# Gate logits in two halves, value projections at steps 12 and 13, idle products in the last batch, tables later in the tail

## The chip, the cores and the metric

The kernel runs on one core of one Trainium2 chip (trn2). The metric is the device time of one execution in microseconds (us). TensorE is the matmul engine, VectorE, ScalarE and GpSimd work on elements, SyncE only issues DMAs. In rows of the profile they are PE (PEld: its weight loads), DVE, ACT, POOL and SP.

## What is computed

The reference takes x (8 batches of 512 tokens, width 256) and a context of the same shape. It adds cross attention and then a mixture of experts:

```python
q, k, v = (split_heads(a) for a in (layernorm(x) @ Wq.T, ctx @ Wk.T, ctx @ Wv.T))   # 16 heads of 16
x = x + (softmax(q @ k.T / 4, masked) @ v merged) @ Wo.T
xt = layernorm(x).reshape(4096, 256)
logits = xt @ Wg                                   # 8 experts
gates = softmax(logits); the best two experts of a token, weights w1, w2
pos = place of the token among those of its expert (cumulative sum), kept below C = 2048
h = gelu(xe @ W1[e] + b1[e]);  ye = h @ W2[e] + b2[e]   # 256 -> 1024 -> 256 per expert
x = x + w1 * ye[idx1, pos1] + w2 * ye[idx2, pos2]
```

## The kernel before

Each engine has its own program, written out in order; semaphores tie them together. Nothing is planned at run time.

**Attention.** Eight batches follow each other. `batches` (L321) runs batches 0 and 1, a loop over pairs for 2 to 5, and batches 6 and 7; the kinds are FIRST, MID and LAST, and in the tail TAIL. A batch has 16 steps (`STEPS`): 4 groups of 4 heads by 4 tiles of 128 keys. In one step TensorE computes four transposed score tiles into `psT` (`scores_t`, L523), four score tiles of pairs three ahead into `psMax` (`scores_max`, L507, which serves the maxima) and the values product of the step before into `psO` (`values`, L535). ScalarE turns each `psT` tile into `probs` (L773). VectorE reduces each pair of `psMax` tiles to row maxima (`take_max`, L960).

**The maxima.** For group g, VectorE lays the maxima out in `npad` (`split_max`, L967), TensorE transposes them (job R), ScalarE copies them to `mx` (L797) and then, at four places of this and the next step (`PUT_STEPS`, `PUT_SLOTS`), into rows of `Qs` (`put_max`, L813). `scores_t` of the first step of group g (steps 0, 4, 8, 12) waits for all four copies. R0n, R1, R2 and R3 run in steps 14, 2, 6 and 10.

**The jobs.** All else on TensorE is a list of jobs, `JOBS` (L71): for each step those in its middle and those at its end. All of them write the one bank `psM`, so each waits (`job_rd`) until the one before has been read. A name ends in n for work for the next batch, in p for work for the batch before. T transposes the normalized x, Q, K and V are projections, N transposes attention outputs, M and O are the output projection, U transposes the second normalized rows `h2`, L is the gate logits, P the cumulative sums of the choices. ScalarE reads the results of T, U, R, M, V and part of Q and K; VectorE those of N, O, L, P and the rest.

**VectorE's order.** After O1 it adds x (L1003), takes statistics, and GpSimd makes the inverse root (`inverse_root`, L1423). VectorE then writes the four tiles of `h2` at steps 7 and 8 (`H2_SLOTS`), and U0 follows at the end of step 8. The gate arithmetic stands at fixed slots of steps 10 to 15 (`GATE_SLOTS`).

**GpSimd's order** in batch b (L1528): first norm, half of an expert's W2 split in two parts, the inverse root and the stores of batch b - 1, the other half, and then `routes` and `scatter` of batch b - 1, which wait for job P. In batch 7, `early_gathers` (L1549) stand ahead of `routes`: they fetch the tokens of four expert tiles that are already known. After batch 7 come the inverse root, stores, routes and scatter of the last batch.

**Experts.** 39 tiles of 256 tokens. `first_product` (L684) has 48 matmuls into `psMax`, `second_product` (L701) 48 into `psT`. The first five tiles (`EARLY`) run in the tail, mixed by hand with the last batch's jobs (L722 to L753), while the tables that say which tokens the other tiles have are made: VectorE's `expert_tables` (L1192), three transposes on TensorE (`transpose_tables`, L664), VectorE's `expert_tables_out` (L1259). With these GpSimd gathers for each further tile first the metas (`gather_meta`), then the tokens (`gather_tokens`), and adds the outputs of finished tiles into `out` (`early_add`, `add_outputs`), each pair after the pair before has landed. From tile 5 on, `expert_step` repeats for each tile.

## Time and profile before

| | |
|---|---|
| runs | 1205.5, 1208.85, 1213.83 us; median 1208.85 |
| profiled execution | 1209.45 us |
| its span, first to last instruction | 1207.9 us |
| mean granted TensorE clock | 0.92 of 2.4 GHz |
| busy, share of span | PE 88%, PEld 61%, ACT 64%, DVE 63%, POOL 48% |
| batches 0 to 7 | 74 to 681 us |
| tail, to the first tile's tokens that GpSimd fetches in the steady order | 681 to 809 us |
| expert tiles in steady order | 809 to 1208 us |

Rows of a timeline give start and length in us, the engine, the line of the kernel, the operation, what it writes and reads with their shapes, how many instructions are merged in the row (x), and in brackets how long the engine was idle before and what ended that. A matmul's record is longer than the step to the next one, since they are pipelined: the start of the next row tells when the engine went on. The windows view gives for a stretch its length, the busy us of PE, PEld, DVE, ACT and POOL with their counts, the granted clock (1.00 is 2.4 GHz, 0.50 is 1.2 GHz), the DMA share and GB/s.

### The profile page before, as it was taken

How to read it: one execution, taken by the hardware profiler on the slowest of the kernel's cores; microseconds unless marked ns; L12 is line 12 of the kernel's file. 1: busy time of each engine (PE TensorE's matmuls, PEld its weight loads, DVE VectorE, ACT ScalarE, POOL GpSimd, SP SyncE). 2: the span in 40 equal slices, each digit the busy share in tenths (PEclk: the TensorE clock that was granted, in tenths of full speed). 3: DMA queues.
4: the chain of work that ended last, by engine and by line, in shares of the span. 5: the costliest groups of instructions: out<-in, count | busy, mean ns of one | idle time of the engine just before them, and what ended most of it. 6: DMA issues, size and time to landing. Idle time of an engine off the chain costs nothing.

```text
span 1207.9 us, 23275 instructions
## 1 busy us (share of the span) xinstructions
PE 1064.5 (88%) x7072; PEld 735.8 (61%) x7073; DVE 762.9 (63%) x1465; ACT 767.5 (64%) x1481; POOL 574.2 (48%) x709
## 2 busy tenths in 40 slices
PE   3288899999998999999888888849999999999996
PEld 1133344344443434434333488849999999999996
DVE  2176677777776777777755267525666665666663
ACT  2047867768776776777757555526767667676763
POOL 5104132342623526235245444656776777676652
PEclk9769999998998989989878599979999999999998
DMA  7829195491953918629116844666545432132310
GB/s 207 105 51 151 65 127 174 73 176 54 132 169 67 183 56 121 180 48 182 54 51 239 321 149 106 175 162 170 131 118 131 119 69 38 38 48 39 50 26 1
DMA packets 66009, 137.60 MB, mean 114 GB/s; under 512 B 13220, under 2 KB 31596, under 8 KB 64356
## 3 DMA queue, kind: packets, MB, share of 16 engines
q1 hardware_dynamic: 36900, 81.27, 32.8%
q0 software_dynamic: 28880, 54.23, 17.7%
q8 instruction: 42, 0.69, 0.3%
q10 hardware_dynamic: 144, 1.05, 0.2%
q14 instruction: 43, 0.35, 0.1%
HBM read 75.70 MB, written 37.28 MB: 94 GB/s over the span
## 4 chain that ended last, share of the span: by engine, by line
PE 63%; DVE 10%; issue 7%; ACT 7%; DMA 6%; POOL 4%; DVEq 1%; POOLq 0%; SPq 0%; ACTq 0%
PE psT L711 15%; PE psMax L694 15%; PE psO L542 8%; PE psT L531 7%; PE psM L563 5%; DVE negmax L964 4%; ACT probs L773 3%; PE psMax L517 2%; PE psM L593 2%; PE psM L577 2%; DMA Qs<-zrows 2%; DMA out<-y,early_meta 2%; ACT Qs L813 2%; PE psM L569 1%; PE psO L680 1%
## 5 line engine op out<-in xcount | busy, mean ns | idle before, releaser
L964 DVE TENSOR_REDUCE negmax<-psMax 128x2 f32<-128x1024 f32 x256 | 310.1, 1222 | 114.3 <-PE psMax L517 112.9
L773 ACT ACTIVATE probs<-psT 128x512 f32<-128x512 f32 x512 | 286.7, 600 | 80.5 <-PE psT L531 75.9
L531 PE MATMUL psT<-Qs,Ks 51*128 51x512 f32 x512 | 217.0, 495 | 37.1 <-ACT probs L773 24.1
L694 PE MATMUL psMax<-XT,W1cur 128*128 128x256 f32 x1872 | 234.6, 284 | 2.2 <-DVE W1cur L1294 2.2
L711 PE MATMUL psT<-Ws,hT 128*128 (+1 forms) x1872 | 233.3, 284 | 1.1 <-DVE hT L1302 1.1
L517 PE MATMUL psMax<-Ks,Qs 51*128 51x512 f32 x512 | 211.6, 499 | 23.2 <-DMA Qs<-zrows 18.4
L694 PEld LDWEIGHTS psMax<-XT,W1cur 128*128 128x128 f32 x1872 | 229.8, 190 | 2.6 <-DVE XT L1282 2.5
L890 ACT ACTIVATE hg<-psMax,bcur 128x256 f32<-128x256 f32 x312 | 130.8, 471 | 156.3 <-PE psMax L694 149.5
L711 PEld LDWEIGHTS psT<-Ws,hT 128*128 128x128 f32 x1872 | 226.2, 191 | 1.5 <-DVE hT L1302 1.0
L1302 DVE TENSOR_TENSOR hT<-hg,hT 128x512 fp32r<-128x512 f32 x156 | 104.6, 690 | 137.0 <-ACT hT L883 137.0
L531 PEld LDWEIGHTS psT<-Qs,Ks 51*128 51x128 f32 x512 | 87.4, 200 | 168.8 <-ACT probs L773 115.4
L542 PE MATMUL psO<-probs,V 128*32 128x512 f32 x1024 | 158.5, 695 | 0.1
L1598 POOL DMA_INDIRECT out<-y,meta_in x68 | 112.0, 1647 | 54.7 <-DVE y L1312 39.2
L517 PEld LDWEIGHTS psMax<-Ks,Qs 51*128 51x128 f32 x512 | 84.7, 202 | 29.0 <-issue 20.1
L1423 POOL TENSOR_TENSOR r<-mv,mhalf 128x4 f32<-128x4 f32 x17 | 17.8, 1045 | 174.7 <-DVE mv L958 174.7
L1294 DVE TENSOR_TENSOR W1cur<-Wraw,W1cur 128x512 fp32r<-128x512 f32 x156 | 97.6, 687 | 4.3 <-ACT W1cur L877 2.5
L1581 POOL DMA_INDIRECT meta_in<-table,rowidx x68 | 67.7, 996 | 55.2 <-POOL rowidx L1578 50.9
L883 ACT CAST hT<-hg 128x512 fp32r<-128x512 f32 x156 | 92.8, 622 | 0.0
L877 ACT CAST W1cur<-Wraw 128x512 fp32r (+1 forms) x156 | 85.3, 621 | 3.6 <-issue 2.5
L1591 POOL DMA_INDIRECT X<-h2d,meta_in x68 | 77.0, 1132 | 20.7 <-issue 20.4
L813 ACT CAST Qs<-mx 2x512 fp32r<-2x512 f32 x128 | 78.9, 616 | 3.1
L1496 POOL DMA_INDIRECT table<-meta,ridx x64 | 64.4, 1007 | 23.7 <-issue 17.1
(199 smaller groups left out, 1102.0 us busy)
## 6 DMA issues: line engine op xcount, KB each, us to landing
wparts<-wsplit POOLq DMA_DIRECT2D x16, 1024.0 KB, 5.5
Ws<-wparts SPq DMA_DIRECT2D x32, 512.0 KB, 4.0
Ws<-wparts SPq DMA_DIRECT2D x10, 1024.0 KB, 11.4
raw<-W POOLq DMA_DIRECT2D x16, 512.0 KB, 7.2
Qs<-Qhi SPq DMA_DIRECT2D x32, 256.0 KB
Ks<-Khi SPq DMA_DIRECT2D x32, 256.0 KB
Wraw<-W SPq DMA_DIRECT2D x16, 512.0 KB, 3.3
Wraw<-W SPq DMA_DIRECT2D x5, 1024.0 KB, 5.6
```

The lines of the kernel that those rows point to most:

```text
L517: last = nc.tensor.matmul(psMax[:, 2 * (qt % 2) + par, :], Qs[rows, q, pair, qt * P:(qt + 1) * P].bitcast(F32R), Ks[rows, q, pair, :].bitc ...
L531: nc.tensor.matmul(psT[:, hh % 2, :], Ks[rows, q, 2 * g + hh // 2, kt * P:(kt + 1) * P].bitcast(F32R), Qs[rows, q, 2 * g + hh // 2, :].bit ...
L542: last = nc.tensor.matmul(psO[32 * hh:32 * hh + 32, :], V[:, q, kt, g * G + hh, :], probs[:, j % 2, hh, :], start=(kt == 0), stop=(kt == Q ...
L694: last = nc.tensor.matmul(psMax[:, f // 2, half], W1cur[:, w, k, f * P:(f + 1) * P].bitcast(F32R), XT[:, a, k, :].bitcast(F32R), start=(k ...
L711: last = nc.tensor.matmul(psT[:, c, 0:D], hT[:, a, f, c * P:(c + 1) * P].bitcast(F32R), Ws[:, slots, 1 + w, f * D:(f + 1) * D].bitcast(F32 ...
L773: nc.scalar.activation(probs[:, j % 2, hh, :], psT[:, hh % 2, :], ACT.Exp, scale=SCALE).then_inc(exp_rd, 1)
L813: nc.scalar.copy(Qs[r:r + 2, q, 2 * g + pl, :].bitcast(F32R), mx[m:m + 2, g % 2, :]).then_inc(mput, 1)
L890: nc.scalar.activation(hg[:, f, :], psMax[:, i, f % 2 * WIDE:(f % 2 + 1) * WIDE], ACT.Gelu, bias=bcur[:, u, f:f + 1]).then_inc(h_g, 1)
L964: v.tensor_reduce(both[:, :, QT * (pair % 2) + qt], psMax[:, 2 * (qt % 2):2 * (qt % 2) + 2, :], AX, ALU.max, negate=True).then_inc(max_rd, 1)
L1294: v.tensor_tensor(W1cur[:, 1, :, cols].bitcast(F32R), first_weights(pos, i), W1cur[:, 0, :, cols], ALU.subtract).then_inc(w1_lo, 1)
L1302: v.tensor_tensor(hT[:, 1, 2 * i:2 * i + 2, :].bitcast(F32R), hg[:, 2 * i:2 * i + 2, :], hT[:, 0, 2 * i:2 * i + 2, :], ALU.subtract).then_ ...
L1598: g.indirect_dma_start(out_rows, bass.IndirectOffsetOnAxis(ap=tokens.bitcast(U32), axis=0), y[:, u, c, :], None, compute_op=ALU.add, bound ...
```

## The change

Four edits:
- V0n moves from the end of step 7 to the end of step 12, V1n from the end of step 11 to the middle of step 13.
- The gate logits L are computed in two parts: token tiles 0 and 1 at the end of step 9, tiles 2 and 3 in the middle of step 10, ahead of R3. The job is told as done after the second part. In the tail L stays whole.
- In batch 7, each of the steps 10 to 15 gets a product of `ident` and `wo_sb` (128x512) into a bank of `psMax` that nobody reads any more.
- In the tail, the tables are transposed in the middle of the second product of tile 3 rather than in the middle of its first product, VectorE reads them after all four parts of tile 3's `hT`, and GpSimd gathers the tokens of tile 5 ahead of the second meta of tile 6.

```diff
--- before.py
+++ after.py
@@ -69,8 +69,8 @@
 
 
 JOBS = [(["T0n"], ["T1n"]), (["N3p"], ["Q0n"]), (["R1"], ["K0n"]), (["M1p"], ["K1n"]), ([], ["Q1n"]), (["N0"], ["O0p"]),
-        (["R2"], ["O1p"]), ([], ["V0n"]), ([], ["U0p"]), (["U1p"], ["Lp"]), (["R3"], ["N1"]), (["M0"], ["V1n"]), ([], []),
-        ([], ["N2"]), (["R0n"], []), ([], ["Pp"])]
+        (["R2"], ["O1p"]), ([], []), ([], ["U0p"]), (["U1p"], ["Lp"]), (["R3"], ["N1"]), (["M0"], []), ([], ["V0n"]),
+        (["V1n"], ["N2"]), (["R0n"], []), ([], ["Pp"])]
 AHEAD = ["T0n", "T1n", "Q0n", "K0n", "K1n", "Q1n", "V0n", "V1n", "R0n"]
 
 
@@ -80,6 +80,7 @@
 
 PUT_STEPS = [14, 2, 6, 10]
 PUT_SLOTS = [(0, 2), (0, 3), (1, 1), (1, 2)]
+KEEP_FROM = STEPS - 2 * LEAD
 FIRST, MID, LAST, TAIL = range(4)
 
 
@@ -532,6 +533,12 @@
                                  Ks[rows, q, 2 * g + hh // 2, kt * P:(kt + 1) * P].bitcast(F32R),
                                  Qs[rows, q, 2 * g + hh // 2, :].bitcast(F32R), start=True, stop=True).then_inc(st_mm, 1)
 
+            def keep_busy(j):
+
+                if j == KEEP_FROM:
+                    pe.wait_ge(max_rd, 4 * NP * NB)
+                nc.tensor.matmul(psMax[:, 0, :], ident[:, :], wo_sb[:, :, :], start=True, stop=True)
+
             def values(b, j, q):
 
                 g, kt = j // QT, j % QT
@@ -543,9 +550,10 @@
                                             probs[:, j % 2, hh, :], start=(kt == 0), stop=(kt == QT - 1))
                 last.then_inc(pv_mm, 1)
 
-            def job(b, kind, name, q, n=None):
+            def job(b, kind, name, q, n=None, tiles=range(QT)):
                 n = number(b, kind, name) if n is None else n
-                wait(pe, job_rd, n)
+                if 0 in tiles:
+                    wait(pe, job_rd, n)
                 context = cT[:, 1 - q, :, :]
                 what = name[0]
                 if what == "T":
@@ -599,7 +607,7 @@
                     for i in range(QT):
                         last = nc.tensor.transpose(psM[:, i * P:(i + 1) * P], h2[:, i, k * P:(k + 1) * P], ident[:, :])
                 elif what == "L":
-                    for qt in range(QT):
+                    for qt in tiles:
                         for k in range(KD):
                             last = nc.tensor.matmul(psM[:, qt * E:(qt + 1) * E], h2T[:, k, qt * P:(qt + 1) * P],
                                                     wg_sb[:, k, :], start=(k == 0), stop=(k == KD - 1))
@@ -608,7 +616,8 @@
                     n = 2 * QT * E
                     nc.tensor.matmul(psM[:, 0:n], upper[:, :], choice[:, :, :, :], start=True, stop=True)
                     last = nc.tensor.matmul(psM[:, n:2 * n], ones[:, :], choice[:, :, :, :], start=True, stop=True)
-                last.then_inc(job_mm, 1)
+                if QT - 1 in tiles:
+                    last.then_inc(job_mm, 1)
 
             pe.wait_ge(setup, 1)
             pe.wait_ge(wload, 16 * 6)
@@ -643,8 +652,12 @@
                         values(b, j - 1, q)
                     elif kind != FIRST:
                         values(b - 1, STEPS - 1, 1 - q)
+                    if j > 0 and "Lp" in JOBS[j - 1][1] and "Lp" in names:
+                        job(b, kind, "Lp", q, None, range(2, QT))
                     for name in amid:
                         job(b, kind, name, q)
+                    if j >= KEEP_FROM and kind == LAST:
+                        keep_busy(j)
                     scores_t(b, kind, j, 2, q)
                     if ahead:
                         scores_max(pb, pair % NP, qt + 1, 1, pq)
@@ -652,7 +665,7 @@
                     if ahead:
                         scores_max(pb, pair % NP, qt + 1, 0, pq)
                     for name in after:
-                        job(b, kind, name, q)
+                        job(b, kind, name, q, None, range(2) if name == "Lp" else range(QT))
             pe.wait_ge(b1_done, 1)
             batches(pe, body)
             values(NB - 1, STEPS - 1, 1)
@@ -742,11 +755,11 @@
             first_product(2)
             transpose_tokens(3, 3, 0)
             second_product(2, early_slot(2))
-            first_product(3, range(0, 4))
+            first_product(3)
+            transpose_tokens(4, 0, 1)
+            second_product(3, early_slot(3), range(0, 4))
             transpose_tables()
-            first_product(3, range(4, 8))
-            transpose_tokens(4, 0, 1)
-            second_product(3, early_slot(3))
+            second_product(3, early_slot(3), range(4, 8))
             first_product(4)
             transpose_tokens(5, 1, 1)
             second_product(4, early_slot(4))
@@ -1383,11 +1396,9 @@
             first_weights_low(3)
             expert_tables()
             early_outputs(2, early[2])
-            hidden_low(3, 0)
-            hidden_low(3, 1)
+            for i in range(KF // 2):
+                hidden_low(3, i)
             expert_tables_out()
-            hidden_low(3, 2)
-            hidden_low(3, 3)
             tokens_low(4)
             first_weights_low(4)
             early_outputs(3, early[3])
@@ -1612,9 +1623,9 @@
             pool.wait_ge(x1_st, 32 * NB)
             for c in range(2):
                 gather_meta(5, 1, c)
-            for c in range(2):
-                gather_meta(6, 2, c)
+            gather_meta(6, 2, 0)
             gather_tokens(5, 1, 1)
+            gather_meta(6, 2, 1)
             early_add(0)
             gather_tokens(6, 2, 1)
             for c in range(2):
```

## Rows read from the trace of the kernel before

**Rows 1.** Windows view, batch 2 and expert tiles: busy us (count) per engine, clock, DMA.
```profile
219.70:294.90 75.20, 70.69 (x399) 32.61 (x398) 57.18 (x104) 55.49 (x102) 30.36 (x47) 0.93 0.61 121
809.00:1207.90 398.90, 386.45 (x3245) 386.04 (x3244) 242.58 (x484) 258.13 (x544) 260.89 (x253) 0.98 0.36 76
```

**Rows 2.** Timeline of TensorE, steps 7 to 9, batch 2: start, length, work, [idle before].
```profile
257.21 2.05 PE L569 MATMUL psM<-wv_sb,cT 128*128 128x128 f32 x16
...
262.08 0.63 PE L600 MATMUL psM<-ident,h 128*128 128x128 f32 x4 [0.50 <-DVE h L1027]
```

**Rows 3.** The timeline of VectorE over the same steps.
```profile
254.99 0.69 DVE L1003 TENSOR_TENSOR x<-psM,xR 128x512 f32<-128x512 f32 x1 [0.70 <-PE psM L593]
...
257.16 2.36 DVE L964 TENSOR_REDUCE negmax<-psMax 128x2 f32<-128x1024 f32 x2
...
261.21 0.73 DVE L1027 TENSOR_SCALAR h<-x,mv,r 128x256 f32<-128x256 f32 x2
```

**Rows 4.** The timeline of ScalarE: the last copy of maxima ahead of step 8.
```profile
257.79 0.61 ACT L813 CAST Qs<-mx 2x512 fp32r<-2x512 f32 x1
```

**Rows 5.** The timeline of TensorE, steps 9 to 11 of batch 2.
```profile
265.63 1.95 PE L604 MATMUL psM<-wg_sb,h2T 128*128 128x8 f32 x16
...
268.26 1.93 PE L542 MATMUL psO<-probs,V 128*32 128x512 f32 x8
270.12 1.11 PE L577 MATMUL psM<-ident,npad 128*128 128x128 f32 x4
...
274.19 1.06 PE L542 MATMUL psO<-probs,V 128*32 128x512 f32 x8
```

**Rows 6.** The timeline of TensorE, steps 11 to 12 of batch 2.
```profile
276.52 2.05 PE L569 MATMUL psM<-wv_sb,cT 128*128 128x128 f32 x16
278.50 0.50 PE L531 MATMUL psT<-Qs,Ks 51*128 51x512 f32 x1
```

**Rows 7.** The timeline of ScalarE: the last copy of maxima ahead of step 12.
```profile
277.75 0.61 ACT L813 CAST Qs<-mx 2x512 fp32r<-2x512 f32 x1
```

**Rows 8.** The timeline of TensorE, steps 13 and 14 of batch 2.
```profile
281.74 0.50 PE L531 MATMUL psT<-Qs,Ks 51*128 51x512 f32 x1 [0.54 <-ACT probs L773]
...
287.14 0.65 PE L577 MATMUL psM<-ident,npad 128*128 128x128 f32 x4 [0.31 <-DVE oq L995]
```

**Rows 9.** Windows view of batch 2, around the gate logits and around step 15.
```profile
264.60:268.00 3.40, 3.39 (x28) 2.57 (x26) 1.86 (x5) 1.58 (x3) 1.00 (x3) 1.00 1.03 396
268.00:271.40 3.40, 3.40 (x18) 1.16 (x16) 1.60 (x3) 1.13 (x3) 0.00 (x0) 0.50 0.20 77
288.50:291.90 3.40, 2.16 (x14) 0.76 (x14) 3.08 (x7) 3.30 (x6) 0.00 (x0) 1.00 0.00 0
291.90:298.70 6.80, 6.65 (x26) 3.32 (x28) 3.98 (x11) 4.63 (x9) 2.04 (x9) 0.50 0.00 0
```

**Rows 10.** The timeline of ScalarE in batch 0: last copy of maxima ahead of step 8.
```profile
110.57 0.61 ACT L813 CAST Qs<-mx 2x512 fp32r<-2x512 f32 x1
```

**Rows 11.** The timeline of TensorE in batch 0: the start of step 8.
```profile
112.59 0.50 PE L531 MATMUL psT<-Qs,Ks 51*128 51x512 f32 x1
```

**Rows 12.** Timeline of TensorE, batch 2: four products of 512 columns.
```profile
227.85 1.98 PE L563 MATMUL psM<-xnT,wq_sb 128*128 128x512 f32 x4 [0.21 <-DVE oq L995]
```

**Rows 13.** The timeline of GpSimd, end of batch 7 and start of the tail.
```profile
682.48 0.21 POOL L1474 COPY basis<-count 128x16 f32<-128x16 f32 x1
...
704.37 1.07 POOL L1423 TENSOR_TENSOR r<-mv,mhalf 128x4 f32<-128x4 f32 x1
```

**Rows 14.** The timeline of TensorE in the tail.
```profile
746.16 0.87 PE L669 MATMUL psM<-ident,tab 128*128 128x128 f32 x3 [4.96 <-DVE tab L1257]
...
808.09 1.11 PE L680 MATMUL psO<-ident,X 128*128 128x128 f32 x4 [16.14 <-DMA X<-h2d,meta_in]
```

**Rows 15.** The timeline of GpSimd in the tail.
```profile
753.25 0.57 POOL L1578 COPY rowidx<-rows_i 128x1 int32<-128x1 int32 x1 [9.37 <-DVE ex L1270]
...
762.48 0.96 POOL L1591 DMA_INDIRECT X<-h2d,meta_in  x1 [0.30 <-issue]
```

## The prediction

> **What bounds the kernel now.** I read the windows view first. A steady attention batch lasts 75.2 us with TensorE busy 70.69, and its clock is 0.93; the expert tiles after 809 us keep TensorE busy 386.45 of 398.90 at clock 0.98 [rows 1]. So TensorE is the bound on average, and a step of a batch costs what TensorE does in it, unless another engine's chain is longer there. I then read the timelines of one loop batch (batch 2) around each edit, to see which chain ends last.
>
> At steps 7 and 8, the value product V0 (16 matmuls, 2.0 us) runs at 257.21, yet TensorE then waits 0.50 us for VectorE before U0 at 262.08 [rows 2]. VectorE works from 254.99 (x1 of O1, then its statistics, three maxima reductions and four rows of h2) to 261.94 (261.21 + 0.73) [rows 3]. Those are in a fixed order and start from O1, ahead of V0. A second lock is ScalarE: step 8 may not start before the last copy of maxima, at 257.79 + 0.61 = 258.40 [rows 4].
>
> At steps 11 and 12, V1 runs from 276.52 to 278.50, and step 12 starts at 278.50 [rows 6]. The copy of maxima that step 12 needs ends at 277.75 + 0.61 = 278.36 [rows 7]. V1 is hidden almost wholly under ScalarE's chain from R3 (ends 271.23 [rows 5]) to that copy: 7.1 us.
>
> Steps 12 to 14 have little idle: 0.54 ahead of 281.74 and 0.31 ahead of R0n at 287.14 [rows 8]. From R0n on, ScalarE's copies of maxima set the start of the next batch again, by the same pattern as before step 12.
>
> The clock falls to 0.50 (1.2 of 2.4 GHz) after the stretch with the gate logits, in which TensorE was busy 3.39 of 3.40 us, with 16 matmuls of 8 columns among it, and again after the stretch in step 15, where it was busy 2.16 of 3.40 [rows 5, 9].
>
> **The change, part by part** (mid batch: batches 1 to 6).
>
> V0 leaves step 7: its 2.0 us end before U0's start is decided, so the gain is 0. Were VectorE's chain elastic, at most 2.0. V1 leaves step 11: gain 278.50 - 278.36 = 0.1, at most 2.0 likewise.
>
> V0 at the end of step 12 and V1 inside step 13: 2 x 2.0 = 4.0 us of matmuls, less the idle that they cover, 0.54 + 0.31 = 0.85: +3.1. Nothing else hides them; with none of the idle covered it is 4.0. Each issues 16 weight loads, 16 matmuls and one ScalarE copy of about 0.6 (the size of the copy in [rows 4]), no DMA. V1's copy must be done before N2, and two pairs of scores lie between: I take 0, at most 0.3. SyncE's staging waits count jobs that stay ahead of V0, so its queue does not move.
>
> Gate logits in halves. From the start of L to the end of R3 is now 265.63 to 271.23, 5.6 us. The values product took 1.93 at the low clock and about 1.0 at the high one (0.87 less), R3's transposes 1.11 against 0.65 (0.46 less) [rows 5, 8]; with a little on the scores, 1.5 us go if the clock stays up. But the second half now stands directly ahead of R3, which needs psM: TensorE waits for VectorE's copy. Nearest rows are the waits for VectorE reading psM, 0.21 to 0.50 [rows 2, 8, 12]; I take 0.5, bounds 0.2 and 0.8. Net -1.0, at most -1.3; if the clock falls all the same, +0.5. VectorE's wait for L moves ahead of step 10's first reduction and queues it by some 2 us. Its reader is scores_max of step 11, over 3 us later: 0, at most 1.2 (half of the 2.36 [rows 3]).
>
> So per mid batch +3.1 - 1.0 - 0.1 = +2.0.
>
> A new gap. With V1 gone, TensorE has nothing from about 276.5 to 278.4, 1.9 us, ahead of step 12. In the stretch ahead of the second fall it missed 3.40 - 2.16 = 1.24 us and the clock fell [rows 9]. So I expect a fall after this gap in about half of the batches (not all: a gap can be cut in two by whatever instants the chip judges at). The fall lands on steps 12 and 13, where TensorE is now the bound; its price is the 1.5 us of step 10: +0.75 a batch. Bounds 0 and 1.5. At steps 7 and 8 the new idle falls into two pieces (257.2 to 258.4, about 261 to 262.1), with work between: I take none.
>
> By rule and row the clock differs here. The trace shows a fall after a stretch with no idle at all [rows 9]. The Trainium skill, "TensorE: Matmul & The Clock Gate", section "HAM oscillation — how this bites in real kernels", has long idle gaps between bursts as what throttles; by it neither the halved logits nor the 1.9 us gap would move the clock, which is the second case below.
>
> Batch 0 has no h2 and no L. V0's place there is worth 112.59 - (110.57 + 0.61) = 1.4 [rows 10, 11], V1's 0.1, the new places cost 3.2 to 4.0: +1.7, with the gap's 0.75 +2.5.
>
> Batch 7 has no V jobs. keep_busy adds six products of 128x512, 0.5 us each [rows 12]: 3.0, or 6 at half clock. GpSimd is the cover: it starts the routes of batch 7 at 682.48 with no idle before, so it came from its gathers and not from a wait for Pp, and it goes on to the r of 704.37, which U0 of the tail needs [rows 13]. So both the 3.0 and anything that a kept clock gains in steps 12 to 15 cost and give 0. If TensorE came later to Pp than GpSimd to those routes, the difference would show. The wait on max_rd costs 0: VectorE reads the last maximum before it copies L, and R3 has already waited for that. Behind it is only the third score of step 10.
>
> Tail. The end is fixed by the tokens of tile 7: TensorE waits 16.14 us for them until 808.09 [rows 14], and after that it is full [rows 1]. They hang on GpSimd's queue from 753.25 [rows 15], through the adds of tiles 0 to 4. The tables are ready at about 746.1 [rows 14]. Now they would be transposed after VectorE's output of tile 2 and one hT (some 2 us, operations like the 0.69 of [rows 3]) and 24 products of 398.90 / 3245 = 0.123 us [rows 1]: 746.1 + 2 + 2.95 + 0.87 = 752, and read out some 1.6 later, 753.6 against 753.25. If these products met the low clock, +3. The gather of tile 5's tokens moves ahead of one meta gather (a fourth of 762.48 - 753.25, 2.3 us [rows 15]); it may wait for the metas just issued, and hold the queue: 0 to 2.3, I take 0.5. TensorE gets tile 5 earlier, but waits longer at 808. Tail: +1, bounds 0 and +5.
>
> **Sum:** 6 x 2.0 = 12.0; gaps 6 x 0.75 = 4.5; batch 0 2.5; tail 1.0: +20. The profiled execution took 1209.45 (span 1207.9 and 1.55 around), 0.6 above the median 1208.85. 1209.45 + 20.0 = 1229.5, against the median **1229**.
>
> **Rivals.**
> - *The clock does not answer.* It falls after the logits as now, and not in the gap. For it: the page's rule on the gap. Against: the two stretches in [rows 9]. Per batch 3.1 + 0.5 - 0.1 = 3.5; 21 + 1.7 + 1 = 23.7: 1233. Chance 0.12.
> - *The second fall goes.* V1 and V0 keep TensorE full up to step 14, and the clock holds into the next batch. Of 291.9 to 298.7 [rows 9] the first 2 us are under ScalarE's chain, so at most half of the other 4.7 is gained, 2.0 after rounding down. Against it: the waits of steps 14 and 15, which precede the fall, stay. 1229.5 - 12 = 1217, without gap falls 1212. Chance 0.17.
> - *Faster.* The two chains are elastic: when V0 and V1 leave, U0 and step 12 come 2.0 earlier each. Place: the releases at 262.08 and 278.50. For it: TensorE is busy 94% of a batch, so removed work should count. Against: VectorE is busy without a break up to 261.94, and the copy ends 0.14 before step 12. It turns the sign once the two places give back over 2.8 (2.0 + 0.75 + the 0.1) of the 4.0. In full: 2.0 - 3.9 = -1.9 a batch, -11.4, batch 0 about -0.8, tail +1: 1198; with the second fall gone too, 1186. Chance 0.08.
> - *The change does not do what it says in batch 7 and the tail:* the idle products meet the low clock and push Pp past GpSimd's gathers (up to 3), and the tables come 3 later: 1235. Chance 0.08.
>
> My own forecast has 0.55.
>
> **The numbers.** Bounds of the likeliest case: gaps 0 or full (4.5 either way), the L wait 0.3 x 6 = 2, tail -1 to +4: 1220 to 1240. Reaching down to the second fall gone and up to the tail's mishap, the range is 1212 to 1241. About 1% (12 us) is what a measurement can tell from no change. Faster by more: 0.07, the elastic chains in full. Within: 0.21, most of the second case and a little of my own. Slower: 0.72.
>
> **What would show it.** In the changed kernel's profile: TensorE idle for about 1.2 and 0.9 us around step 8, and U0 still about 7.1 us after x1 of O1 (V0 for nothing); 1.9 us idle before step 12, released by a Qs copy; from the start of step 12 to R0n some 11.7 us against 8.6 now; clock 1.00 over step 10 in batches 1 to 6, with a wait of 0.5 ahead of R3; in part of the batches a fall in step 12 or 13; batches of some 78 us; clock up in batch 7's steps 12 to 15 but r of the tail no earlier; tile 7's tokens about 1 us later relative to U0 of the tail. I am wrong if U0 or step 12 move with V0 and V1, or if the clock now holds over steps 15 and 0.

## The result and the profile after

The changed kernel was timed twice. First: median 1253.86 us (4 runs, 1238.53 to 1260.46) against 1207.76 for the kernel before, ratio **1.0283 (95% interval 1.0193 to 1.0373)**. Again with more rounds (after_again, below): 1252.88 against 1208.63, ratio **1.0336 (1.0284 to 1.0387)**. The ratios leave out disturbed executions that the medians hold, so they say some +34 to +41 us where the medians differ by 44 to 46. The direction was forecast, the size was not: +20 was said, with 1241 as the upper end.

The profiled execution took 1247.29 us, 37.8 more than that of before. Its page: span, TensorE's busy time, and the granted clock in 40 slices.

```profile
span 1245.7 us, 23299 instructions
PE 1074.5 (86%) x7084; PEld 742.8 (60%) x7085; DVE 761.6 (61%) x1465; ACT 770.5 (62%) x1481; POOL 576.1 (46%) x709
PEclk9678899998998979799887989888999999999998
```

TensorE's share fell from 88 to 86%: it waits more. Over the whole execution its mean granted clock is the same, 0.92 in both; over batches 0 to 6, where V0 and V1 moved, it is lower. The windows view of these seven batches, before and then after:

```profile
74.00:598.60 524.60, 485.34 (x2713) 217.73 (x2713) 388.43 (x668) 386.51 (x702) 189.10 (x288) 0.93 0.60 119
```
```profile
70.50:629.40 558.90, 495.36 (x2713) 222.31 (x2713) 387.83 (x668) 389.40 (x703) 189.12 (x288) 0.92 0.57 111
```

The timeline of TensorE, batch 2, from step 8 to V1n (start, length, [idle before]):

```profile
265.61 0.50 PE L532 MATMUL psT<-Qs,Ks 51*128 51x512 f32 x1 [1.27 <-ACT Qs L826]
...
269.15 0.63 PE L608 MATMUL psM<-ident,h 128*128 128x128 f32 x4 [0.85 <-DVE h L1040]
...
276.77 0.65 PE L585 MATMUL psM<-ident,npad 128*128 128x128 f32 x4 [0.36 <-DVE small L1024]
...
284.69 0.49 PE L532 MATMUL psT<-Qs,Ks 51*128 51x512 f32 x1 [2.00 <-ACT Qs L826]
...
288.56 2.36 PE L577 MATMUL psM<-wv_sb,cT 128*128 128x128 f32 x16
...
292.51 2.05 PE L577 MATMUL psM<-wv_sb,cT 128*128 128x128 f32 x16
```

The two places that V0 and V1 left are idle time now: 1.27 + 0.85 around step 8, 2.00 ahead of step 12. The same chains end them as before [rows 2, 7]. VectorE's timeline has x1 of O1 at 262.07:

```profile
262.07 0.69 DVE L1016 TENSOR_TENSOR x<-psM,xR 128x512 f32<-128x512 f32 x1 [0.70 <-PE psM L601]
...
266.50 0.73 DVE L1040 TENSOR_SCALAR h<-x,mv,r 128x256 f32<-128x256 f32 x2
```

From x1 to U0 it is 269.15 - 262.07 = 7.08 us, and was 262.08 - 254.99 = 7.09 [rows 2, 3].

Then the windows view of the same kernel: batch 2; the stretch ahead of step 12 and the two behind it; a stretch of batch 4; the expert tiles.

```profile
227.00:305.40 78.40, 69.71 (x397) 31.89 (x396) 56.80 (x102) 55.79 (x101) 30.36 (x47) 0.96 0.59 117
282.40:285.80 3.40, 1.40 (x12) 0.65 (x12) 1.95 (x6) 3.26 (x7) 1.51 (x2) 1.00 0.45 181
285.80:289.20 3.40, 3.40 (x15) 1.15 (x9) 2.28 (x5) 2.10 (x5) 0.00 (x0) 0.50 0.89 284
289.20:292.60 3.40, 3.40 (x28) 2.07 (x27) 1.67 (x2) 1.70 (x4) 0.00 (x0) 1.00 0.00 0
439.40:453.10 13.70, 11.70 (x45) 5.16 (x46) 7.77 (x16) 8.60 (x16) 2.90 (x5) 0.50 0.33 115
844.10:1245.70 401.60, 388.17 (x3248) 387.56 (x3248) 242.15 (x484) 258.18 (x544) 263.32 (x253) 0.98 0.37 75
```

In batch 2 the clock drops to 0.50 right behind the gap, on work that now bounds the step, and so it does in batches 1, 3 and 6. Step 12 is at the low clock in every batch from 0 to 6, not in half of them. But in batches 4 and 5 the fall does not begin at this gap: the clock goes down in step 10 and stays down for 13.7 us, over steps 10 to 12. Batch 4, the stretch ahead of the fall and two rows of TensorE's timeline:

```profile
436.00:439.40 3.40, 2.94 (x22) 2.09 (x22) 2.29 (x5) 1.34 (x3) 1.40 (x3) 1.00 0.03 12
```
```profile
437.26 0.65 PE L585 MATMUL psM<-ident,npad 128*128 128x128 f32 x4 [0.36 <-DVE small L1024]
...
446.81 0.79 PE L532 MATMUL psT<-Qs,Ks 51*128 51x512 f32 x1 [1.51 <-ACT Qs L826]
```

The gap ahead of step 12 (1.51 us here) lies inside the low stretch, so it cannot be what let the clock go in step 10.

**Where the 37.8 us lie.** Up to the routes of batch 7: 711.10 - 682.48 = 28.6 [rows 13]. From there to r of the tail 2.6 more, to the first `rowidx` 2.9, to tile 7's tokens 1.9, to the end 1.8 [rows 13 to 15]. Seen by batches it is more than 28.6: batches 0 to 6 took 558.9 us for 524.6, 34.3 more, but the first step began 3.5 us earlier (70.5 for 74.0), and batch 7 took less to its r. The rows of GpSimd and, last, of TensorE:

```profile
711.10 0.21 POOL L1485 COPY basis<-count 128x16 f32<-128x16 f32 x1
719.88 0.21 POOL L1488 TENSOR_TENSOR basis<-basis,prefix 128x16 f32<-128x16 f32 x1 [8.57 <-issue]
...
735.56 1.07 POOL L1434 TENSOR_TENSOR r<-mv,mhalf 128x4 f32<-128x4 f32 x1
...
787.32 0.19 POOL L1589 COPY rowidx<-rows_i 128x1 int32<-128x1 int32 x1 [10.34 <-DVE ex L1283]
...
794.63 0.95 POOL L1602 DMA_INDIRECT X<-h2d,meta_in  x1 [1.20 <-DMA meta_in<-table,rowidx]
```
```profile
844.07 1.12 PE L693 MATMUL psO<-ident,X 128*128 128x128 f32 x4 [18.70 <-DMA X<-h2d,meta_in]
```

The length of a step is taken below from ScalarE's timeline, as the distance between the first `probs` of two steps. Neither of the two profiles has a whole mid batch at full clock to compare; the experiments gave a pair.

### The profile page after: what moved, and what is told of

Its sections match the earlier page's. It is cut to its first block, busy times and chain, and to the rows that moved or that the text cites. A ratio compares the mean times of both kernels' runs of the same rounds, so it can differ in the third digit from the quotient of the medians.

```text
span 1245.7 us, 23299 instructions
## 1 busy us (share of the span) xinstructions
PE 1074.5 (86%) x7084; PEld 742.8 (60%) x7085; DVE 761.6 (61%) x1465; ACT 770.5 (62%) x1481; POOL 576.1 (46%) x709
## 4 chain that ended last, share of the span: by engine, by line
PE 61%; DVE 9%; ACT 9%; issue 8%; DMA 7%; POOL 4%; DVEq 1%; POOLq 1%; SPq 0%; ACTq 0%
PE psT L724 15%; PE psMax L707 14%; PE psO L549 7%; PE psT L532 6%; PE psM L571 4%; ACT probs L786 4%; DVE negmax L977 3%; ACT Qs L826 3%; PE psM L577 3%; PE psMax L518 2%; PE psM L601 2%; DMA out<-y,early_meta 2%; PE psM L585 2%; DMA Qs<-zrows 1%; POOL out L1609 1%
## 5 line engine op out<-in xcount | busy, mean ns | idle before, releaser
L724 PE MATMUL psT<-Ws,hT 128*128 (+1 forms) x1872 | 236.8, 286 | 4.6 <-DVE hT L1315 4.6
L518 PE MATMUL psMax<-Ks,Qs 51*128 51x512 f32 x512 | 215.0, 507 | 20.9 <-DMA Qs<-zrows 14.6
L724 PEld LDWEIGHTS psT<-Ws,hT 128*128 128x128 f32 x1872 | 229.3, 193 | 5.2 <-DVE y L1325 3.8
L549 PE MATMUL psO<-probs,V 128*32 128x512 f32 x1024 | 153.5, 675 | 0.6 <-ACT probs L786 0.6
L1507 POOL DMA_INDIRECT table<-meta,ridx x64 | 64.8, 1012 | 23.7 <-issue 17.1
```

Of the source, the lines that this page charges most:

```text
L518: last = nc.tensor.matmul(psMax[:, 2 * (qt % 2) + par, :], Qs[rows, q, pair, qt * P:(qt + 1) * P].bitcast(F32R), Ks[rows, q, pair, :].bitc ...
L549: last = nc.tensor.matmul(psO[32 * hh:32 * hh + 32, :], V[:, q, kt, g * G + hh, :], probs[:, j % 2, hh, :], start=(kt == 0), stop=(kt == Q ...
L724: last = nc.tensor.matmul(psT[:, c, 0:D], hT[:, a, f, c * P:(c + 1) * P].bitcast(F32R), Ws[:, slots, 1 + w, f * D:(f + 1) * D].bitcast(F32 ...
```

## The experiments

Theory A: V0 and V1 gave nothing back at steps 7 and 11, cost 3.1 us a batch in steps 12 and 13, and the places that they left let TensorE's clock fall on steps that TensorE bounds. Theory B: no such link; V0 and V1 cost at 12 and 13 what they cost, and the clock wanders whatever stands at 7 and 11.

### The four edits alone

**v_only**: only the lists of jobs.

```diff
-        (["R2"], ["O1p"]), ([], ["V0n"]), ([], ["U0p"]), (["U1p"], ["Lp"]), (["R3"], ["N1"]), (["M0"], ["V1n"]), ([], []),
-        ([], ["N2"]), ...
+        (["R2"], ["O1p"]), ([], []), ([], ["U0p"]), (["U1p"], ["Lp"]), (["R3"], ["N1"]), (["M0"], []), ([], ["V0n"]),
+        (["V1n"], ["N2"]), ...
```

> The kernel before with the value projections alone moved (V0n to the end of step 12, V1n to the middle of step 13). Theory A (the moved products leave idle time behind them, for chains of VectorE and ScalarE set the ends of steps 7 and 11; and this idle time lets TensorE's clock fall): nearly the whole loss is here, +30 us, of which 6 x 3.0 + 1.7 = 20 are work and the rest falls of the clock in steps 8 to 12. Theory B (the loss comes from the tail and the idle products): +10 or less. Theory C (elastic chains, the moves are harmless): within 5 us of the kernel before.

Measured: 1241.58, ratio 1.0273 (1.0230 to 1.0315).

**l_only**: only `tiles` in `job`, the second half ahead of R3, `range(2)` at the end of step 9.

```diff
+                    if j > 0 and "Lp" in JOBS[j - 1][1] and "Lp" in names:
+                        job(b, kind, "Lp", q, None, range(2, QT))
```

> The kernel before with the gate logits alone in halves. Theory A: the clock stays at 1.00 over step 10 of batches 1 to 6, the end of R3 comes 0.9 to 1.0 us earlier in each, -6 us in all. Theory B (the wait of R3 for VectorE's copy, or VectorE queued behind it, eats the gain): 0 to +5.

Measured: 1208.10, ratio 0.9981 (0.9945 to 1.0018). Steps 9 and 10 take 3.93 + 6.47 = 10.40 in batches 4 and 5, against 4.82 + 6.46 = 11.28 in batch 2 of before: -0.88 where -1.0 was forecast (where the clock does not fall behind the whole logits, as in batch 5 of before_again below, these steps take 4.81 + 5.06 = 9.87, and the halves cost 0.53); the wait ahead of R3 is the 0.36 of the changed kernel's timeline above, not 0.5. The fall behind the logits is gone, and batch 2 holds the full clock throughout:

```profile
224.10:296.70 72.60, 66.88 (x397) 30.95 (x396) 56.76 (x102) 55.30 (x101) 30.39 (x47) 1.00 0.63 126
```

Little of this is left in sum: batches 1 to 6 take 451.0 us, and 452.1 and 450.0 in the two profiles of before. Step 0 is still at the low clock in five of the six.

**keep_only**: only `keep_busy` in batch 7.

```diff
+                    if j >= KEEP_FROM and kind == LAST:
+                        keep_busy(j)
```

> The kernel before with the idle products of batch 7 alone. Theory A: GpSimd sets the pace from batch 7's h2 to the tail's r, so a clock at 1.00 in steps 12 to 15 gives 0; TensorE then idles some 5 us ahead of the tail's U0, the clock falls there, +2. Theory B (the clock kept up is worth its 3 us of work): -3 or better.

Measured: 1206.87, ratio 0.9982 (0.9948 to 1.0016). It costs nothing, though the term was mis-sized. In the changed kernel's timeline one product is two instructions and takes 1.0 us at full clock, twice what I took from [rows 12]:

```profile
689.17 1.02 PE L540 MATMUL psMax<-wo_sb,ident 128*128 128x512 f32 x2
```

**tail_only**: only the later tables and the moved gather.

```diff
-            for c in range(2):
-                gather_meta(6, 2, c)
...
-            gather_tokens(5, 1, 1)
+            gather_meta(6, 2, 0)
...
+            gather_meta(6, 2, 1)
```

> The kernel before with the later table transposes and the other order of gathers alone. Theory A: tables 1 us later, as in the changed kernel (from the start of GpSimd's routes for the last batch to its first row index 27.6 us before, 28.6 after), and the adds of the first tiles 1 to 2 us later in all: +1 to +3. Theory B (the tail's own order carries the tail's 9 us of loss): +6 to +9.

Measured: 1212.16, ratio 1.0035 (1.0001 to 1.0069): +4 where +1 was forecast.

So nearly all of the loss comes with the move of V0 and V1, and their own work (20 us by the forecast's sum, 1.7%) does not fill it.

### The whole change without the move, and the kernel before again

**no_v**: the changed kernel with V0n back at step 7 and V1n at step 11. **l_keep**: the kernel before with the halves and `keep_busy`. **before_again**: the kernel before once more, for a second profile.

```diff
-        (["R2"], ["O1p"]), ([], []), ([], ["U0p"]), ... (["M0"], []), ([], ["V0n"]),
-        (["V1n"], ["N2"]), ...
+        (["R2"], ["O1p"]), ([], ["V0n"]), ([], ["U0p"]), ... (["M0"], ["V1n"]), ([], []),
+        ([], ["N2"]), ...
```

> The changed kernel with V0 and V1 back at steps 7 and 11: logits in halves, idle products in batch 7 and the later tables stay. If the move of V0 and V1 is the cause of the loss and the other three edits only add up (0.9981, 0.9982 and 1.0035 alone), 0.996 to 1.004, no low clock in steps 12 and 13. If part of the loss needs the edits together, 1.008 or more. Over it, the whole change (1.028) then shows what the move costs in its company.

> The kernel before with two of the four edits: logits in halves and idle products in batch 7. Alone each gave 0.998. If both are hidden or given back, 0.996 to 1.002; a version that beats the kernel before would show 0.995 or less.

> The kernel before, unchanged, for a second profile of it on this chip: 1198 to 1218 us, and the step lengths of its batches equal within 0.1 us wherever the clock is full. It shows how much of a difference of tails (from the last batch's routes to the end) comes from one execution to another: 2 us or less if the tail is stable, up to 7 if it varies as it did between the variants.

Measured: no_v 1212.39, ratio 1.0018 (0.9987 to 1.0050); l_keep 1213.40, ratio 1.0030 (1.0000 to 1.0061); before_again 1209.88. Three edits together are no change, and no combination beat the kernel before. The two profiles of before differ by 5.0 us between r of batch 7 and the end (567.6 and 572.6) with nothing changed, so a tail a few us longer in one profile proves little.

### V0 or V1

**v0_only** moves V0n alone to the end of step 12, **v1_only** V1n alone to the middle of step 13.

```diff
-        (["R2"], ["O1p"]), ([], ["V0n"]), ...  (["M0"], ["V1n"]), ([], []),
+        (["R2"], ["O1p"]), ([], []), ...  (["M0"], ["V1n"]), ([], ["V0n"]),
```
```diff
-        ... (["M0"], ["V1n"]), ([], []),
-        ([], ["N2"]), ...
+        ... (["M0"], []), ([], []),
+        (["V1n"], ["N2"]), ...
```

> V0n alone moved from step 7 to the end of step 12; V1n stays at step 11. Theory A: 7 and 8 together unchanged, step 12 1.5 us longer, 1.7 with its neighbour; no 1.9 us gap before step 12; some falls at step 9 in place of the one after the logits: +10 to +15. If the work is all that counts and the removal is free to gain: 0.

> V1n alone moved from step 11 to the middle of step 13; V0n stays at step 7. Theory A: 1.9 us idle before step 12, with a fall of the clock on step 12 in about half of the batches; step 13 1.7 us longer: +14 to +22, more than with V0n alone moved.

Measured: v0_only 1229.55, ratio 1.0172 (1.0129 to 1.0215); v1_only 1238.79, ratio 1.0266 (1.0215 to 1.0318). Each alone costs well over its work: by the steps at full clock V0's move is 1.1 us a batch and V1's 2.0, some 7 and 12 us in six batches, against some 21 and 32 by time. In v0_only, with the place at step 7 empty, steps 8 and 9 take 4.85 + 6.39 in batch 3, 4.15 + 4.81 in batch 4 at full clock. In v1_only, with the place at step 11 empty, steps 12 and 13 take 4.90 + 7.48 in batch 3, 3.24 + 5.24 in batch 4. Where the longer steps are, the clock is low, and they follow the emptied place, though not each time: steps 8 or 9 are low in four of the mid batches of v0_only but in none of v_only, which has the same empty place, and step 12 is low in three of six in both v1_only and v_only. The two losses do not add up (4.4% against 2.7% for both).

### Less work where V0 and V1 stood

**v_less**: the kernel before with only the first key tile of V0n and V1n computed. It leaves out the values of the other three key tiles, so its outputs, and the data behind the values, are not those of the reference; what is read from it is the timing of the attention steps, whose instructions are otherwise the same.

```diff
-                    for kt in range(QT):
+                    for kt in range(QT if isinstance(b, int) and b < 0 else 1):
```

> The kernel before, with 14 of the 16 matmuls of each value projection V0n and V1n left out in batches 0 to 6 (they stay at steps 7 and 11, and are done nowhere else; the values of those batches are not computed). TensorE has 1.8 us less work at each of 14 places, 25 us. Theory A (rigid chains, and the clock falls in the idle time left behind): step 8's U0 and step 12 start at the same distance as before from x1 of O1 and from R3; falls at half of the places; no gain, 0 to +12. Theory C (elastic chains): -15 to -25.

Measured: 1221.10, ratio **1.0073 (1.0027 to 1.0118)**. In the timeline 4 of the 16 matmuls of each V are left (this count holds where the expectation has another one): 2 x 12 x 7 = 168 fewer, 21 us at 2.0 / 16 each. Steps 7 and 8 take 3.97 + 3.84 = 7.81, before 4.36 + 3.45 = 7.81; step 11 takes 4.84 in both. So the removed work gained 0, which ends the rival of the elastic chains, and the kernel became slower. Where, batch 4 shows: step 12's first row of TensorE, then the windows view ahead of step 12, and behind it.

```profile
431.48 0.54 PE L531 MATMUL psT<-Qs,Ks 51*128 51x512 f32 x1 [1.27 <-ACT Qs L813]
```
```profile
428.40:431.80 3.40, 2.11 (x14) 1.30 (x12) 2.48 (x8) 3.00 (x6) 0.00 (x0) 1.00 0.99 329
431.80:445.50 13.70, 13.44 (x54) 4.54 (x52) 8.15 (x15) 6.58 (x13) 0.00 (x0) 0.50 0.01 3
```

TensorE waits 1.27 us ahead of step 12 there, and then the clock is low over steps 12 to 14: 4.59, 5.29, 6.44 us for 2.92, 3.18, 5.49. Batch 5 has the same, batch 2 a fall of one step; batches 1, 3 and 6 wait as long there (1.19 to 1.27 us) without one. Nothing stands in these steps that the kernel before does not have. Theory B has no reason for that.

### Filling the emptied places

`idle(b, kind, j, n)` issues n products of `ident` and `wo_sb` (128x512) into psM at the end of step j, batches 0 to 6, once the last job has been read.

```diff
+                for _ in range(n):
+                    nc.tensor.matmul(psM[:, :], ident[:, :], wo_sb[:, :, :], start=True, stop=True)
...
+                    if j in IDLE and kind != LAST:
+                        idle(b, kind, j, IDLE[j])
```

**v_filled** is v_only with n = 4 at steps 7 and 11, **v_filled2** v_only with n = 2 there, **v1_filled** v1_only with n = 2 at step 11.

> The kernel with the value projections alone moved, and four idle products (ident times wo_sb, 128x512, 0.5 us each, into psM, read by nobody) at the ends of steps 7 and 11 of batches 0 to 6, where the projections stood: 28 us more of matmul work. Theory A (the idle time left behind costs falls of the clock, and the places themselves are free): faster than with the projections alone moved by its share of falls, 8 to 15 us, so +20 to +27 against the kernel before; clock 1.00 in steps 8 to 12 of batches 1 to 6 but for the fall after the logits. Theory B (the falls don't come from the gaps): +45 to +60.

> The value projections at steps 12 and 13 as in v_only, and at the ends of steps 7 and 11, where they stood, two products of ident and wo_sb (128x512) into psM that nobody reads, batches 0 to 6. In v_filled four such products took 4 us at each place; two should take 2.0 us, as long as V0 or V1. So TensorE is as busy in steps 7 to 11 as in the kernel before and has 4 us more in steps 12 and 13. Theory A (the emptied places let the clock fall, the added 4 us are real work): no fall behind steps 7 and 11, steps 7 and 8 together 7.8 us, step 11 4.8, step 12 4.4 to 4.7, step 13 4.9; about 3.1 x 6 + 1.7 = 20 us over the kernel before, 1.01 to 1.02 of it, so 10 to 15 us under v_only although it has 28 us more TensorE work. Theory B (steps 12 and 13 cost what they cost, whatever stands at steps 7 and 11): as v_only or slower, 1.027 or more, with step 12 at 6 to 7 us in several batches.

> Only V1 moved, to the middle of step 13, as in v1_only (1.0266), and two idle products of 1.0 us at the end of step 11, batches 0 to 6. Theory A: the step behind the gap no longer falls to the low clock: step 11 4.8, step 12 3.1 to 3.3, step 13 about 5.2; the real work is then about 2.0 us a batch, 1.008 to 1.014. Theory B (V1 in step 13 is itself what costs: it delays N2, R0n and the next batch's maxima): 1.024 to 1.03, with the longer steps at 13 to 15 in every batch, clock high or low.

Measured: v_filled 1251.05, ratio 1.0339 (1.0298 to 1.0380): each product took 1.0 us, 4 us a place, of which some 1.6 stood on the path (steps 7 and 8 5.95 + 3.44, step 11 6.18), but the clock fell in none of the steps 7 to 13 of batches 1 to 6. These took 489.1 us, 37.0 more than in the first profile of before, about what 3.1 of moved work and 3.3 of products a batch make (38.4). The forecast of +20 to +27 missed, since it had the products at 0.5 us each. v_filled2: 1236.22, ratio 1.0231 (1.0184 to 1.0279). v1_filled: 1236.21, ratio 1.0246 (1.0187 to 1.0305).

In v_filled2 the 28 us of products cost nothing: steps 7 and 8 take 4.23 + 3.57 = 7.80, step 11 4.52, as in v_only. They lie under ScalarE's chain, and step 12 starts at once behind them:

```profile
280.84 1.98 PE L541 MATMUL psM<-wo_sb,ident 128*128 128x512 f32 x4
282.83 0.50 PE L532 MATMUL psT<-Qs,Ks 51*128 51x512 f32 x1
```

Step 12 is 4.67 in all six mid batches, where v_only had 7.75, 6.17 and 7.22 in three. This holds over all profiles: with step 11 empty, step 12 is at the low clock in three mid batches of v_only, three of v1_only, and in all six of both profiles of the changed kernel; with V1 whole or two or four products there, in none of the mid batches of any profile. And here are two whole batches at full clock, batch 5 of before_again and batch 2 of v_filled2:

```profile
448.90:520.90 72.00, 66.67 (x398) 30.67 (x396) 57.06 (x102) 55.40 (x102) 30.45 (x47) 1.00 0.63 127
```
```profile
226.90:302.00 75.10, 70.25 (x405) 32.01 (x405) 57.19 (x102) 55.42 (x102) 30.39 (x47) 1.00 0.61 122
```

75.10 - 72.00 = **3.1 us**: what the move of V0 and V1 costs a batch in work, near the 3.0 of the forecast. Its parts are others: steps 12 and 13 take 9.58 for 6.09, 3.5 more, and steps 11 and 14 give 0.4 back. But by time v_filled2 and v_only are not told apart (their intervals overlap). With the logits whole, falls in steps 9 to 11 remained. v1_filled is level with v1_only as well, where 1.008 to 1.014 was expected; its profile had long falls in steps 9 to 11 of batches 2 and 3. So the gap alone was not yet settled, and the same was done in the whole change, where the logits are halved.

**after_filled**: the changed kernel with n = 2 at steps 7 and 11. **after_fill11**: n = 2 at step 11 alone. **after_again**: the changed kernel.

> The changed kernel with two idle products (2.0 us) at the ends of steps 7 and 11, batches 0 to 6, 28 us of added TensorE work. Theory A (the emptied places let the clock fall): clock full from step 1 to step 14 of most batches, batches of some 75.7 us against 78 to 82 in the changed kernel, and with the tail 1.008 to 1.018. Theory B (V0 and V1 cost what they cost in steps 12 and 13): 1.026 or more, with steps 12 and 13 slow in several batches.

> The changed kernel with two idle products (2.0 us) at the end of step 11 alone, batches 0 to 6. Theory A, gap by gap: the gap before step 12 is the one that costs, so step 12 takes 4.67 in all batches, while falls over steps 8 and 9 (behind the gap at step 7) may stay: 5 us or more under the changed kernel. Theory B: as the changed kernel, or slower by the 14 us of products.

> The changed kernel, unchanged, timed against the kernel before on one chip in more rounds than the first time (1.0283, interval 1.0193 to 1.0373), so that it can be set against after_filled (1.0224). If the emptied places cost what the batches of the profiles show (16 us in seven batches), 1.030 or more; if they cost nothing in the time, 1.020 to 1.024.

Measured: after_again 1.0336 (1.0284 to 1.0387), after_filled **1.0224 (1.0173 to 1.0274)**, after_fill11 1.0298 (1.0236 to 1.0361). The first two intervals just fail to meet (that of the changed kernel's first timing, 1.0193 to 1.0373, holds 1.0224): 28 us of added products made the kernel about 13 us faster. Each row is batches 0 to 6 of one profile, for no_v, after_again, after_filled in turn; the clock is the first number behind the engines.

```profile
72.80:591.70 518.90, 478.14 (x2713) 215.79 (x2713) 387.46 (x670) 386.66 (x702) 189.14 (x288) 0.95 0.61 120
```
```profile
72.70:639.60 566.90, 506.08 (x2715) 226.52 (x2715) 389.21 (x669) 389.59 (x703) 189.55 (x288) 0.89 0.56 110
```
```profile
73.80:616.40 542.60, 502.50 (x2771) 224.39 (x2771) 388.78 (x672) 388.49 (x703) 189.69 (x288) 0.95 0.58 115
```

With the places full, the clock is 0.95 again, as without the move, and 542.6 - 518.9 = 23.7 us are left, about the 20.3 of the work (6 x 3.1 + 1.7). With the places empty it is 0.89, and 24.3 us more; the first profile of the same kernel, at 0.92 and 558.9 us, has 16.3 more, nearer to the 13 us by time. In after_filled the clock holds for two whole batches on end:

```profile
388.70:535.50 146.80, 137.17 (x787) 62.39 (x786) 110.64 (x194) 107.00 (x195) 56.99 (x82) 1.00 0.60 124
```

Place by place, in us of a step (batches 1 to 6; * the clock is below 0.95 in the step; at full clock a filled step 8 is 0.6 shorter because step 7 is 0.6 longer, 7.8 us together):

| | step 8 | step 9 | step 12 |
|---|---|---|---|
| after_again | 4.83* 4.87* 4.86* 4.16 4.85* 4.84* | 5.55* 5.38* 5.40* 3.93 5.47* 5.49* | 6.25* 6.81* 6.82* 6.92* 6.85* 6.26* |
| after_fill11 | 4.84* 4.85* 4.16 4.85* 4.15 4.07 | 5.57* 5.51* 3.93 5.54* 3.93 3.98 | 4.67 4.66 4.39 4.66 4.67 4.66 |
| after_filled | 3.47 3.57 3.58 3.58 3.58 3.48 | 3.98 3.92 3.92 3.92 3.93 3.98 | 4.69 4.67 4.67 4.66 4.68 4.67 |

Filling step 11 takes the falls from step 12 (in batch 3 of after_fill11 one came earlier instead, with 8.57 for step 11; the profiled execution took 1255.0 us against the median 1251.77, so the pattern is read and not the sum); filling step 7 takes them from steps 8 and 9. The falls that begin in step 10, in four of the mid batches of after_again, are one in after_fill11 and none in after_filled, though step 11 comes behind them; the runs do not show by what link. In after_fill11 other falls stand in their place: steps 15 and 0 are low in six and five of the mid batches, in after_again in one and one. By time, after_fill11 lies between the two and is told apart from neither.

### The other place where the clock falls

**fill1**: the kernel before with one product at the end of step 15. **l_fill1**: the same with the logits in halves.

```diff
+IDLE = {15: 1}
```

> The kernel before with one idle product (1.0 us) at the end of step 15, batches 0 to 6. If the second fall of the clock, over step 15 and step 0 of the next batch, comes from the idle time of TensorE there, one product in that idle time keeps the clock up in a part of the batches: 0.990 to 0.998. If the product meets TensorE where it is the bound, or the fall comes all the same: 1.002 to 1.006 (7 products of 1 us).

> The gate logits in halves as in l_only (0.9981) and one idle product at the end of step 15, batches 0 to 6. In l_only the clock stayed up behind the logits and fell later, over steps 15 and 0, so what the halves gave was given back there. If the product keeps the clock in that place: 0.980 to 0.992, and low clock over the attention part of well under 75 us. If falls only move to another place: 0.997 to 1.003, low clock as in l_only.

Measured: fill1 1233.59, ratio 1.0205 (1.0149 to 1.0260); l_fill1 1225.36, ratio 1.0141 (1.0097 to 1.0185). Both forecasts missed, by my own edit. The product comes behind job P and may not write psM until VectorE has read it. The timeline of TensorE, batch 1 of fill1:

```profile
218.65 1.13 PE L541 MATMUL psM<-wo_sb,ident 128*128 128x512 f32 x2 [1.84 <-DVE prefix L1024]
```

In the kernel before the scores of the next step run ahead of that read. Step 15 went from 3.65 to 5.75 at full clock and to 6.2 to 9.2 in the other mid batches, where the clock fell about the new wait. So idle work helps only where the engine has nothing else and no wait of its own; whether the fall in steps 15 and 0 could be kept off from another bank was not tried.

## Why the prediction was right and wrong

- **V0 leaving step 7 gains 0.** Held: 7.08 us from x1 to U0 against 7.09, and 7.80 or 7.81 for steps 7 and 8 with V0 whole, cut, gone or replaced.
- **V1 leaving step 11 gains 0.1, V0 and V1 at 12 and 13 cost 3.1.** The sum held, +3.0 for a measured 75.10 - 72.00 = 3.1, in part by luck: steps 12 and 13 cost 3.5, step 11 gave 0.3 back (4.52 for 4.84) and step 14 another 0.08.
- **The halved logits, -1.0.** Held in size: -0.88, and the fall behind them went, as the profile's rows had promised [rows 9].
- **"A fall after this gap in about half of the batches", +0.75 each. This step failed.** Step 12 was at the low clock in every batch, in both profiles (with the logits whole, in v_only and v1_only, it was in half of the mid batches, as said). The price of one fall in step 12 was right: 6.22 - 4.67 = 1.55 in batch 2. The number was not, nor the length: in batches 4 and 5 the clock was low from step 10 on, ahead of the gap, to step 12, which costs 1.92 in step 11 (6.44 for 4.52) and 2.2 to 2.3 in step 12 (6.88 to 6.96 for 4.67).
- **"At steps 7 and 8 ... I take none." This failed too.** Steps 8 and 9 of batches 5 and 6 take 4.85 + 5.49 for 4.16 + 3.92, 2.3 us each; in after_again it is five batches of six. The argument, that the idle falls in two pieces with work between, was no reason.
- **Batch 0, +2.5.** It was 79.8 - 72.5 = 7.3, with low clock in steps 10 to 12. Together, batches 1 to 6 were forecast at 12 + 4.5 and cost 26.9 in the first pair of profiles (479.1 against 452.1), 38.9 in the second (488.8 against 450.0). 6 x (3.1 - 0.88) = 13.3 of that is what the sum had for the moved work and the halved logits; the rest, 13.6 and 25.6 where 4.5 was put, is put down to the clock.
- **keep_busy, 0.** Held, although each product takes 1.0 and not 0.5: from r of batch 7 to its routes it is 42.2 us in both kernels.
- **Tail, +1.** 9.2 in the profile (2.6 + 2.9 + 1.9 + 1.8), of which executions of an unchanged kernel differ by up to 5.0; in the second pair the stretch from r of batch 7 to the end is 572.6 before and 572.2 after, no longer at all. By time tail_only says +4. The 8.57 us of issue ahead of 719.88 (6.48 before) and the clock, which is low at U0 of the tail and was full there before, are what the trace shows of it. Which part is the edit's, stays open.

Of the rivals, "the clock does not answer" is refuted: the fall behind the logits went with the halves, and step 12 fell with step 11 empty. "The second fall goes" is not borne out: steps 15 and 0 hold the clock into batches 5 and 6, but so they do into batches 3 and 5 in before_again. "Faster" fell with v_less. Of the mishap, Pp was not pushed past the gathers (42.2 us in both); the first row index came 2.9 us later behind r of the tail in the profile, near the 3 of that rival.

The rule of long idle gaps, which the prediction took from the Trainium skill, "TensorE: Matmul & The Clock Gate", section "HAM oscillation — how this bites in real kernels", does not hold for this kernel: the longest idle time of TensorE around steps 8 and 12 is 2.00 us, and the clock fell behind it, and behind 1.27 in v_less. The Trainium skill, "TensorE: Matmul & The Clock Gate", section "A second HAM failure mode: psum-queue depth-cycling", also tells of a clock that swings where the engine idles briefly and often between groups of matmuls; with that the traces here agree (waits of 1.27 to 2.00 us).

Open: why the clock stays low for one step in one batch and for three in the next with the same instructions, why it then falls in step 10, ahead of the emptied place, why step 12 fell in all mid batches with the logits halved and in half of them with the logits whole, and why v_filled2 gained in its batches (545.0 against 555.9) but hardly in its time.

## What to carry to other kernels

Where TensorE's clock reacts to short waits, an instruction hidden under another engine's chain is not free to take away: what hides in a wait also keeps the clock for the steps behind it. So cost a move twice, for the work at its new place and for the idle time at its old one, and let the range reach to a fall in every batch, longer than one step, where the gap stands ahead of work that TensorE bounds. To test it, fill the gap with products that nobody reads: if the time drops with more work, the idle time was what cost. Read the clock of the steps behind it too: here all the fillings kept step 12 at full clock, but only one, in the whole change, lowered the time by more than the intervals.

## What the runs showed that I had not expected

- 21 us less TensorE work made the kernel 0.7% slower (v_less), and 28 us more made another one 1.1% faster (after_filled against after_again).
- The clock fell behind waits of 1.27 and 2.00 us. It stayed at 0.50 for 13.7 us in which TensorE was busy 11.70 (changed kernel, batch 4) and for 13.7 us in which it was busy 13.44 (v_less, batch 4).
- A 128x512 product of two f32 tiles is two instructions and takes 1.0 us at 1.00, 1.91 at 0.50.
- Steps at full clock repeat within 0.1 us from execution to execution (4.36 + 3.45, 2.92, 3.17 in both profiles of before), while whole batches of that kernel take 72.0 to 79.0 us by where the clock falls.
